# Four adjacency row sums taken from column blocks, and three tiles' score products moved from GpSimd to VectorE

### What is the reference?

```python
def layer0(x, adj, W, b):
    deg = adj.sum(axis=1)
    dis = (deg + 1e-8) ** (-0.5)
    a_norm = dis[:, None] * adj * dis[None, :]
    return (a_norm @ x) @ W.T + b

def layer2(x, adj_a, adj_b, W_sa, a_sa, W_gcnb, b_gcnb, Wa, ba, Wb, bb):
    attn_a = sigmoid(concatenate([adj_a @ x, x], axis=1) @ Wa.T + ba)
    attn_b = sigmoid(concatenate([adj_b @ x, x], axis=1) @ Wb.T + bb)
    h = x @ W_sa
    scores = (h @ a_sa[0, :256])[:, None] + (h @ a_sa[0, 256:])[None, :]
    e = where(adj_a != 0, exp(-leaky_relu(scores, 0.01)), 0.0)
    x_a = (e / (e.sum(axis=1, keepdims=True) + 1e-5)) @ h
    x_b = adj_b @ (x @ W_gcnb) + b_gcnb
    return sigmoid(attn_a * x_a + attn_b * x_b)

x = layernorm(x + layer0(x, adj, ...))
x = layernorm(x + layer1(x, adj, ...))    # masked softmax attention over adj
x = layernorm(x + layer2(x, adj, adj, ...))
x = layernorm(x + adj @ (x @ W3.T + b3))
```

### Which lines change?

In the first layer the natural rows of the last four tiles (12 to 15) are no longer loaded. Instead VectorE adds up the eight pairs of the last column block as they lie in SBUF (seven adds of 128 x 1024 and one of 128 x 512), since column sums of the transposed adjacency are row sums of the adjacency; four small matmuls with a column of ones bring the sums across partitions. So that all of this block is there in time, the first six groups take only three blocks each; the last block's six pairs follow, first for one half of the features, then, behind the degrees, for the other; the two groups left end the stage. The last block's two last pairs are loaded ahead of their turn. There are six buffers for high halves instead of four. The second layer's first loads wait for the end of the first layer's products. At the end of the second layer the score products of tiles 13, 14 and 15 are made by VectorE, multiplied and summed in one instruction each, twelve in all, in place of twelve on GpSimd and twelve on ScalarE.

```diff
 NU = NT // UJ
 HJ = 2
 NH = NT // HJ
-PAIRS0 = 4
+LATE = 3
+PAIRS0 = 6
 SLOTS0 = 13
 NATS = 4
...
-        pairs0 += [(m, c) for c in range(2, NC) for m in (NP - 2, NP - 1)]
+        LASTC = NC - 1
+        pairs0 = [(m, c) for m in range(NP - 2) for c in range(LASTC)]
+        HALVED = len(pairs0)
+        pairs0 += [(m, LASTC) for m in range(NP - 2)]
+        ENDING = len(pairs0)
+        pairs0 += [(m, c) for c in range(NC) for m in (NP - 2, NP - 1)]
+        loads0 = list(range(ENDING)) + [len(pairs0) - 2, len(pairs0) - 1] + list(range(ENDING, len(pairs0) - 2))
+        load_index = {n: i for i, n in enumerate(loads0)}
+        folded = list(range(HALVED, ENDING)) + [len(pairs0) - 2, len(pairs0) - 1]
+        TT = ring[:, 0:2, :]
         last_pair = {c: max(n for n, p in enumerate(pairs0) if p[1] == c) for c in range(NC)}
 
...
+            return load_index[n] % SLOTS0
+
+        def pair_turn(n):
+
+            return load_index[n] // SLOTS0
+
+        def mh(n):
+
+            i = n % PAIRS0
+            return MH[:, i, :, :] if i < PAIRS0 - 2 else T0[:, 2 * (i - PAIRS0 + 3):2 * (i - PAIRS0 + 4), :]
+
         def turned_sums(c):
 
             at = NT - 2 * DK * (c % 2 + 1)
...
@@ -263,10 +285,10 @@
 
             def load_pair(n):
                 m, c = pairs0[n]
-                if n >= SLOTS0:
-                    sp.wait_ge(done0, n - SLOTS0 + 1)
-                sp.dma_start(A[:, n % SLOTS0, :, :], adj_halves[m, :, :, c * CW:c * CW + CW])\
-                    .then_inc(pair_loaded[n % SLOTS0], 16)
+                if pair_turn(n):
+                    sp.wait_ge(done0, loads0[load_index[n] - SLOTS0] + 1)
+                sp.dma_start(A[:, slot(n), :, :], adj_halves[m, :, :, c * CW:c * CW + CW])\
+                    .then_inc(pair_loaded[slot(n)], 16)
 
             def load_natural(t):
 
...
-                load_natural(2 * m + 3)
-                load_x(m + 1)
-                load_pair(4 * m + 3)
+            for m in range(1, NP - 2):
+                load_pair(3 * m)
+                load_pair(3 * m + 1)
+                if m < NP - 3:
+                    load_natural(2 * m + 2)
+                load_pair(3 * m + 2)
+                if m < NP - 3:
+                    load_natural(2 * m + 3)
+                    load_x(m + 1)
                 if m == 1:
                     sp.dma_start(bias0[:, :], T["b0"].partition_broadcast(P)).then_inc(b0_loaded, 16)
-            n = 4 * (NP - 3)
-            load_pair(n)
-            load_pair(n + 1)
-            load_natural(NT - 4)
-            load_pair(n + 2)
-            load_natural(NT - 3)
+                if m >= NP - 4:
+                    load_pair(HALVED + 2 * (m - NP + 4))
+                    load_pair(HALVED + 2 * (m - NP + 4) + 1)
+            for n in range(HALVED + 4, ENDING):
+                load_pair(n)
+            load_pair(len(pairs0) - 2)
+            load_pair(len(pairs0) - 1)
             load_x(NP - 2)
             load_x(NP - 1)
-            load_natural(NT - 2)
-            load_pair(n + 3)
-            load_natural(NT - 1)
-            load_pair(n + 4)
-            load_pair(n + 5)
-            load_pair(n + 6)
             sp.dma_start(W0T, weight("W0T")).then_inc(w0_loaded, 16)
-            load_pair(n + 7)
+            load_pair(ENDING)
+            load_pair(ENDING + 1)
+            load_pair(ENDING + 2)
             load_all(sp, [(Wedge_raw, weight("edge_w")), (Wsup_raw, weight("weight")),
                           (nodew[:, :], T["node_w"].rearrange("d o -> (d o)").partition_broadcast(P)),
                           (bias1[:, :], T["b1"].partition_broadcast(P))], w1_loaded)
-            for n in range(n + 8, len(pairs0)):
+            for n in range(ENDING + 3, len(pairs0) - 2):
                 load_pair(n)
             sp.wait_ge(wlr_out, 1)
             load_all(sp, [(GW[:, 2, :], T["Wa"][0, D:2 * D].partition_broadcast(P)),
...
@@ -332,11 +351,10 @@
                                base=0, pattern=[[-1, P]], channel_multiplier=1).then_inc(made, 1)
             pool.wait_ge(made, 4)
 
-            def inverse_degrees(m):
-
-                t = slice(2 * m, 2 * m + 2)
-                pool.wait_ge(deg_read, m + 1)
-                pool.tensor_tensor(dis[:, t], dis[:, t], mhalf[:, 0:2], ALU.pow).then_inc(dis_ready, 1)
+            def inverse_degrees(i, t):
+
+                pool.wait_ge(deg_read, i + 1)
+                pool.tensor_tensor(dis[:, t], dis[:, t], mhalf[:, 0:t.stop - t.start], ALU.pow).then_inc(dis_ready, 1)
 
             def add_bias(m):
                 pool.wait_ge(b0_loaded, 16)
@@ -344,11 +362,13 @@
                 for t in (2 * m, 2 * m + 1):
                     pool.tensor_tensor(X[:, t, :], X[:, t, :], bias0[:, :], ALU.add).then_inc(bias_added0, 1)
 
-            inverse_degrees(0)
-            inverse_degrees(1)
+            inverse_degrees(0, slice(0, 2))
+            inverse_degrees(1, slice(2, 4))
             for m in range(NP):
-                if m + 2 < NP:
-                    inverse_degrees(m + 2)
+                if m + 2 < NP - 2:
+                    inverse_degrees(m + 2, slice(2 * m + 4, 2 * m + 6))
+                if m == NP - 2:
+                    inverse_degrees(m, slice(NT - TC, NT))
                 add_bias(m)
             for c in range(NC):
                 t = slice(TC * c, TC * c + TC)
...
             scale_pair(NP - 2)
-            high(n)
-            sum_natural(NT - 2)
-            high(n + 1)
             scale_pair(NP - 1)
-            high(n + 2)
             act.wait_ge(w0_loaded, 16)
             act.activation(W0H[:, :, :], W0T, ACT.Copy).then_inc(w0_high, 1)
-            high(n + 3)
-            high(n + 4)
+            high(ENDING + 2)
             act.wait_ge(w1_loaded, 64)
             act.activation(EdgeH[:, :, :], Wedge_raw, ACT.Copy).then_inc(w1_high, 1)
             act.activation(SupH[:, :, :], Wsup_raw, ACT.Copy).then_inc(w1_high, 1)
+            high(ENDING + 3)
+            high(ENDING + 4)
+            n = ENDING
...
+            def half_product(n, k):
+
+                m, c = pairs0[n]
+                pe.wait_ge(low0, n + 1)
+                fc = slice(k * P, k * P + P)
+                for r in range(2):
+                    jt = 2 * m + r
+                    pe.wait_ge(features0, jt + 1)
+                    for i, (u, w) in enumerate(((UH, mh(n)), (UH, ML0[:, slot(n), :, :]), (UL, mh(n)))):
+                        last = pe.matmul(PS[:, 2 * c + k, :], u[:, jt, fc], w[:, r, :],
+                                         start=(jt == 0 and i == 0), stop=(jt == NT - 1 and i == 2))
+                return last
+
             def product(n):
 
                 m, c = pairs0[n]
                 pe.wait_ge(low0, n + 1)
                 for r in range(2):
                     pe.wait_ge(features0, 2 * m + r + 1)
-                    last = tile_product(pe, 2 * m + r, MH[:, n % PAIRS0, r, :], ML0[:, n % SLOTS0, r, :], 2 * c)
+                    last = tile_product(pe, 2 * m + r, mh(n)[:, r, :], ML0[:, slot(n), r, :], 2 * c)
                 last.then_inc(done0, 1)
+
+            def degrees():
+
+                pe.wait_ge(deg_summed, 1)
+                for j in range(TC):
+                    last = pe.matmul(PS[:, 7, j:j + 1], TT[:, 0, j * P:j * P + P], ones[:, 0:1],
+                                     start=True, stop=True)
+                last.then_inc(deg_out, 1)
 
             def rows(c):
 
@@ -478,13 +518,21 @@
             pe.wait_ge(made, 4)
             product(0)
             attention_vectors()
-            product(1)
-            product(2)
+            for n in range(1, HALVED):
+                product(n)
+            for n in range(HALVED, ENDING - 1):
+                half_product(n, 0)
             pe.wait_ge(gw_made, 1)
-            for n in range(3, last_pair[1] + 2):
+            degrees()
+            half_product(ENDING - 1, 0)
+            pe.wait_ge(deg_read, NP - 1)
+            for n in range(HALVED, ENDING):
+                half_product(n, 1).then_inc(done0, 1)
...
-                v.tensor_tensor(ML0[:, i, :, :], A[:, i, :, :], MH[:, n % PAIRS0, :, :].bitcast(F32),
+                v.tensor_tensor(ML0[:, slot(n), :, :], A[:, slot(n), :, :], mh(n).bitcast(F32),
                                 ALU.subtract).then_inc(low0, 1)
+
+            def fold(i):
+
+                n = folded[i]
+                v.wait_ge(pair_loaded[slot(n)], 16 * pair_turn(n) + 16)
+                if i == 1:
+                    steps(v.tensor_tensor(TT, A[:, slot(folded[0]), :, :], A[:, slot(n), :, :], ALU.add))
+                if i > 1:
+                    steps.wait()
+                    steps(v.tensor_tensor(TT, TT, A[:, slot(n), :, :], ALU.add))
+
+            def fold_halves():
+
+                steps.wait()
+                v.tensor_tensor(TT[:, 0, :], TT[:, 0, :], TT[:, 1, :], ALU.add).then_inc(deg_summed, 1)
+
+            def folded_degrees():
+
+                t = slice(NT - TC, NT)
+                v.wait_ge(deg_out, 1)
```

(188 more changed lines are left out.)

7 lines of the change are left out of this document (removed).

### Where does the old version spend its time?

How to read it: one execution, slowest core, us unless ns; L and a number is a source line. 1 busy time by engine, 2 the same in 40 slices (tenths; PEclk the granted TensorE clock), 3 DMA queues, 4 the chain that set the end, 5 groups by cost and what they waited for, 6 DMA issues and landing times.

```text
span 663.2 us, 9874 instructions
## 1 busy us (share of the span) xinstructions
PE 630.4 (95%) x3648; PEld 547.9 (83%) x3648; DVE 560.9 (85%) x991; ACT 396.7 (60%) x636; POOL 133.0 (20%) x147
## 2 busy tenths in 40 slices
PE   1999989999999999999998999999999999999996
PEld 1887768888899999999986778888888878888896
DVE  4677679788888999999989999889989987967666
ACT  4565464554555656565789989688688436434320
POOL 0031340253034333444246000000100110100001
PEclk9999979999999999999999999999999999999999
DMA  8999991000313123223242332212212253283501
GB/s 328 400 400 398 404 377 77 1 2 1 128 64 125 68 76 117 86 106 127 65 134 67 116 107 95 96 65 95 96 62 66 66 213 126 88 292 132 187 1 63
DMA packets 39118, 91.46 MB, mean 138 GB/s; under 512 B 3616, under 2 KB 10400, under 8 KB 34976
## 3 DMA queue, kind: packets, MB, share of 16 engines
q1 hardware_dynamic: 39072, 90.85, 38.4%
HBM read 88.74 MB, written 2.10 MB: 137 GB/s over the span
## 4 chain that ended last, share of the span: by engine, by line
PE 64%; DVE 17%; issue 11%; POOL 4%; ACT 2%; DMA 1%; SPq 0%; POOLq 0%; DVEq 0%; ACTq 0%
PE PS L162 21%; PE PS L812 10%; PE PS L1577 9%; PE PS L176 7%; PE PS L781 7%; PE PS L799 3%; PE PS L1591 3%; POOL X L345 2%; DVE WL L994 1%; PE PS L785 1%; DMA A<-adjT 1%; DVE Zacc L1745 1%; DVE EL L1683 1%; DVE EM L1675 1%; DVE ring L983 1%
## 5 line engine op out<-in xcount | busy, mean ns | idle before, releaser
L162 PE MATMUL PS<-MH,UH 128*128 128x512 f32 x256 | 104.5, 408 | 19.8 <-DVE UL L520 13.3
L162 PE MATMUL PS<-MH,UL 128*128 128x512 f32 x256 | 102.3, 400 | 0.0
L162 PE MATMUL PS<-ML,UH 128*128 128x512 f32 x256 | 102.1, 399 | 0.0
L162 PEld LDWEIGHTS PS<-MH,UH 128*128 128x128 f32 x256 | 49.3, 192 | 34.2 <-issue 14.2
L883 ACT ACTIVATE WH<-PS 128x512 fp32r<-128x512 f32 x64 | 37.7, 595 | 64.5 <-PE PS L799 64.4
L203 POOL TENSOR_TENSOR rstd<-rstd,mhalf 128x4 f32<-128x4 f32 (+1 forms) x9 | 12.5, 1386 | 285.6 <-DVE rstd L198 285.6
L1339 ACT ACTIVATE MH<-ring 128x1024 fp32r<-128x1024 f32 x32 | 33.8, 1059 | 51.1 <-PE PS L1577 34.3
L955 POOL TENSOR_TENSOR row_dots<-X,GW 128x256 f32<-128x256 f32 x64 | 52.7, 853 | 55.7 <-DVE X L1028 41.4
L162 PEld LDWEIGHTS PS<-MH,UL 128*128 128x128 f32 x256 | 49.2, 192 | 11.8
L162 PEld LDWEIGHTS PS<-ML,UH 128*128 128x128 f32 x256 | 49.4, 193 | 10.6
L812 PE MATMUL PS<-UH,WH 128*128 128x256 f32 x192 | 56.0, 292 | 0.3 <-DVE WL L994 0.3
(11 more groups left out here) (208 smaller groups left out, 1843.7 us busy)
## 6 DMA issues: line engine op xcount, KB each, us to landing
natural<-adj SPq DMA_DIRECT2D x16, 1024.0 KB, 14.0
A<-adjT SPq DMA_DIRECT2D x32, 512.0 KB, 13.3
ring<-adj SPq DMA_DIRECT2D x16, 1024.0 KB, 4.8
ring<-adjT SPq DMA_DIRECT2D x32, 512.0 KB, 3.6
ring<-adjT SPq DMA_DIRECT2D x16, 1024.0 KB, 5.6
X<-x SPq DMA_DIRECT2D x8, 256.0 KB, 14.0
out<-X SPq DMA_DIRECT2D x3, 512.0 KB, 3.5
out<-X SPq DMA_DIRECT2D x2, 256.0 KB, 2.2
```

Of the source, the lines that this page charges most:

```text
L162: last = pe.matmul(PS[:, bank + k, :], u[:, jt, fc], m, start=(jt == 0 and n == 0), stop=(jt == NT - 1 and n == 2))
```

### What were the times without the change?

| | |
|---|---|
| median of 3 runs | 665.77 us (665.72 to 666.42) |
| the profiled execution | 665.51 us, span 663.2 us |
| busy TensorE / VectorE / ScalarE / GpSimd | 630.4 / 560.9 / 396.7 / 133.0 us |
| the chain that ended last | TensorE 64%, VectorE 17%, issue 11%, GpSimd 4%, ScalarE 2%, DMA 1% |
| GB/s in the first seven fortieths of the span (16.6 us each) | 328, 400, 400, 398, 404, 377, 77 |

### What happened to the run time?

Run time went up by 0.74%.

The changed kernel takes 670.47 us (669.93 to 671.41, four runs) against 665.75 us before: 1.0074 times as long, 95% interval 1.0061 to 1.0087, so 4.7 us slower. The profiled execution took 671.41 us, with a span of 669.6 us against 663.2 us; in the spans the difference is 6.4 us.

A forecast was written before the change was run, and what follows sets the result against it. TensorE was taken to set the end of the first layer. 665.8 us before, plus 5.9 us there, minus 2 us at the seam to layer three, gave 669.7 us, range 663.5 to 674.5.

The forecast's parts named there:

- the seam: Into layer three: GpSimd's products hold the inverse root back, VectorE idles 2.54 us; the change was taken to win 2 us.
- the early wait: First layer, behind tile 11's sum: VectorE waits 3.3 us for two folded pairs, so product 15 starts near 70.5 us.
- the most that can be won: First layer: TensorE's 4.1 us of waits and about 3 us of half clock, about 7 us, no more.
- The starved groups: First layer: each group has 8 us of TensorE work for 9.8 us of transfers, so TensorE waits in each.
- the late product 15: First layer: product 15 starts near 70.5 us with seventeen pairs left, ending the stage at 116.4 us, 3.7 us later.
- the wait at the fifth halved pair: First layer: VectorE needs 16 us up to this pair, TensorE needs it after 13.4; 2 us more.

### Why was the prediction right, and where its sum was off?

The forecast was 669.7 us, slower by 3.9 us, as 5.9 us lost in the first layer and 2 us won at the seam between the second and the third. Measured were 670.47 us, slower by 4.7 us. In this part a product is one pair's matmuls, counted from 0; product 15 is the first one of row tiles 10 and 11, and the halved pairs are the last block's six, done first for one half of the features. With each half of the change run by itself, the degrees' half cost 9.0 us (674.99 us) and the score products' half won 4.2 us (661.77 us against 665.99 us). Direction and range held; both terms were too small, and their errors, 3.1 and 2.2 us, partly cancelled, so that the forecast lay within 0.8 us is in part luck.

**The main cause of the outcome.** The first layer ends 9.7 us later (start of its last `rows` matmul, 125.7 us before and 135.4 us after), because TensorE waits more often in the new order and VectorE's adds hold it up, while the smaller traffic gives back less than that. Kernels with single parts left out divide the 9.7 us, by their profiles:

| kernel | last `rows` matmul starts | difference |
|---|---|---|
| before | 125.7 us | |
| before, four natural tiles' transfers left out | 120.2 us | -5.5: fewer transfers |
| changed, first add later and six adds left out | 127.7 us | +7.5: block order, halved pairs, degree matmuls, buffers, not parted further |
| changed | 135.4 us | +7.7: VectorE's adds and the early wait for the last block |

What the smaller traffic brings is real, 6.1 us in the time of that kernel (659.89 us). It is spent twice. With three blocks for each two row tiles TensorE has 8.2 us of work for transfers that were put at 9.8 (in the trace after, two natural tiles that VectorE waits for are 10.2 us apart), so it runs dry in group after group: 7.8 us of waits with the adds out of the way, against 2.1 us in the old order without the four tiles, which is 5.7 of the 7.5 us. The degree matmuls, 0.8 us there from start to start of what stands around them, are another part; the halves and the six buffers were not measured alone, and that kernel also sums fewer natural tiles than the one without the transfers. And VectorE makes TensorE wait again in the changed kernel: its early wait for the last block's pairs at 65.9 us (2.44 us, and 2.33 us with six adds left out, so the adds are not its cause), its chain of adds at 88.0 us (2.67 us, gone with them), each time with a stretch of half clock behind it.

**What limits the kernel there, and the most that can be won.** The prediction said that about 7 us are to be won: 4.1 us of waits and 3 us of slow clock. Right, and nearly in size: 6.1 us in the run that only left the transfers out, with 2.1 us of the waits still there and no slow clock.

**The starved groups.** That the new order makes TensorE wait in each group, for natural tiles that come late, was right in the main: gaps of 1.77 us at 28 us, 1.06 at 47.5, 1.06 at 57.7, and 2.44 at 65.9. For the two in the middle the trace after shows the data as the cause: VectorE waits for each of these natural tiles, and the product that needs its degree starts 7.5 us later. The first gap has another. VectorE takes up the sum of tile 3 at 21.55 us without waiting for data, straight behind a copy for which it had waited 3.70 us for TensorE:

```profile
20.94 0.69 DVE L646 COPY GW<-PS 128x512 f32<-128x512 f32 x1 [3.70 <-PE PS L474]
21.55 2.27 DVE L555 TENSOR_REDUCE deg<-natural 128x1 f32<-128x2048 f32 x1
...
39.94 2.29 DVE L555 TENSOR_REDUCE deg<-natural 128x1 f32<-128x2048 f32 x1 [1.57 <-DMA natural<-adj]
...
50.16 2.29 DVE L555 TENSOR_REDUCE deg<-natural 128x1 f32<-128x2048 f32 x1 [1.58 <-DMA natural<-adj]
```

The kernel before has the same copy and sum at 20.58 and 21.18 us and no gap, since its group has a fourth product to go on with; so about 1.8 us of the waits come with the new order and are not put down to a transfer in the trace. In the second group no gap is seen after the change, where TensorE had run at half clock from 29.7 to 32.7 us; with the adds and the early wait out of the way it is there, 1.06 us at 37.1 us. Tile 11's data was forecast for 60.7 us; its sum on ScalarE starts at 60.08 with no wait, so it lay there a little sooner. Product 15 was forecast for 70.5 us and started at 71.01.

**That the early wait sets product 15's start** was right in itself: with the first add behind pair 17's low half the product started at 67.37. That it is worth 3 us in the end was wrong, and was my expectation for that run: it took 671.68 us, no less than the changed kernel. VectorE's chain ahead of the fifth halved pair was one add longer, TensorE met the same wait of 2.65 us, and the half clock lasted longer behind it. With six adds out, the same move brought the time from 668.16 to 663.33 us. The two costs hide each other: without the adds alone 2.3 us are won, without the early wait alone nothing, without both 7.1 us (670.47 - 663.33).

**The term that was mis-sized.** The sum put the first layer's loss at 3.7 us for the late product 15 and 2 us for the wait at the fifth halved pair; that is 5.7 and not the 5.9 us that were carried on, and its own figures for that wait, 16 and 13.4 us, give 2.6 and not 2. From 71.01 us the products up to the first `rows` matmul at 112.2 took 41.2 us, where 13 pairs at 2.72 us are 35.4. The other 5.8 us are: the wait, 2.67 (forecast 2); a half product at half clock, 1.4; the degree matmuls, 1.0; small gaps and restarts, about 0.7. The prediction priced the half clock for the kernel before and left it out behind the wait that it had itself foreseen, and it gave degrees and restart together 0.5 us. It also took 2.67 us for a pair where the timeline's pitch is 2.72, on 17 pairs 0.9 us after against 0.5 us on nine pairs before. Together these account within 0.2 us for the 4.0 us between the 5.7 and the 9.7 us of the traces: 3.3 us in that stretch (5.8 where wait, degrees and restart were put at 2.5), 0.5 for product 15, 0.4 for the pitch.

**The seam.** GpSimd's products for tile 13 held back the inverse root of tile 14, and VectorE stood 2.54 us: right.

```profile
337.91 4.53 POOL L955 TENSOR_TENSOR row_dots<-X,GW 128x256 f32<-128x256 f32 x4 [10.07 <-ACT row_dots L868]
342.40 0.55 POOL L946 TENSOR_TENSOR rstd<-rstd,mhalf 128x1 f32<-128x1 f32 x1
```

The first line has more: GpSimd had stood idle 10.07 us until ScalarE's sums gave the one product buffer free, so the root came late because it was queued behind products that were themselves late. Alone, the score products' half won 3.3 us in the span and 4.2 us by medians, not 2. The 2 us did not follow from the figures given with them: 1.7 us of gap filled and 3 us back from faster operations, against 5.4 us of reductions, leave VectorE 0.7 us longer. That a gain was forecast all the same was no result of the sum. Three sizes were off. A reduction costs 0.35 us from start to start (0.42 by itself), not 0.45, so twelve cost VectorE 4.1 us and not 5.4. The whole gap of 2.54 us went, and the operations that ran slow beside GpSimd give back about 4.7 us from start to start and not 3; 2.5 + 4.7 - 4.1 = 3.1 us, and VectorE's timeline is 3.2 us ahead of the kernel before from there on (the mask step at 362.77 us starts at 359.56). And ScalarE was left out of the sum: it loses twelve sums of 0.42 us and the accumulator reads behind them. TensorE's waits between 330 and 380 us fell from 4.4 to 1.7 us, 2.7 of the 3.3.

VectorE's operations of 128x1024 elements with both inputs in SBUF take 1.22 us alone and up to 1.76 us while GpSimd works; with GpSimd's products gone the whole stretch runs at 1.22. The Trainium skill, "SBUF — State Buffer", section "SBUF: two separate sides", says that VectorE and GpSimd share one pair of ports as an exclusive lock that a VectorE operation with two SBUF inputs takes against a GpSimd operation reading SBUF. The trace agrees in part: GpSimd's multiply, 0.74 us at its median, took up to 1.72 us in the same stretch, so both are held up. But the VectorE operations are each up to 0.54 us longer, less than one whole multiply, so that either waits for the whole of the other is not what the trace shows.

### What carries over to other kernels?

Transfers left out are won only if the bottleneck engine's work still arrives in step with them: set the transfer time of a group against the bottleneck engine's work in it, for the new order as for the old one, before counting the saving. When a late, long chain moves to another engine, count that engine's operations up to the first item that the bottleneck waits for; taking out one of two waits in series can show nothing until the other is gone too. Two changes in one kernel should be timed apart: here one won 4.2 us and was hidden by the other's 9.0.

### What did the runs show that was not expected?

The granted clock does not follow the length of one wait. After 1.77 us of waiting at 28 us it fell in the changed kernel (0.85 in the window from 24 us), and after 1.75 us at the same place in the kernel without the adds it stayed at 1.00. In the kernel with the first add moved, it stayed at full for five matmuls behind 2.65 us of waiting that ended at 85.7 us and then fell, for longer than behind the changed kernel's 2.67 us that ended at 88.0 (0.64 against 0.81 in the same window). From the length of one gap alone the clock could not be forecast in this kernel.

The spread between runs was not explained. The kernel with the first add moved and six adds left out, with every window at full clock in its profile, ran within 0.9 us (663.15 to 664.06), and the one with only the adds out within 2.7 us (666.54 to 669.22). But the kernel before without the four tiles' transfers showed no slow window either and ran within 2.1 us (659.70 to 661.80), and in the kernel with the adds out, runs of 669.00 and 668.50 us had higher mean clocks (0.996 and 0.997) than the two fastest, 666.54 and 666.85 us (0.995 and 0.992). The profiled run of that kernel was the fastest of ten, 1.6 us under the median, so a trace of one run can differ from the median by more than a small effect is worth.
